# A product-key layer's gated one-hot matrices, stored token by token instead of row by row

## The edit

`hw` is stored as (piece, token, y) where it was (piece, y, token). VectorE writes it through a rearranged view: its loop still goes over y and then the 16 tokens, the inputs are read as before, but neighbours in that order now land 32 elements (64 bytes) apart. A small matmul reads its 32 moving columns from neighbouring addresses where they stood 16 elements (32 bytes) apart. The weights `hx[:, :, t]` are read as before, 16 elements apart.

```diff
-        hots = [(a.take(P, TB, dtype=F16), a.take(YC, TB, dtype=F16), a.take(PIECES, YC, TB, dtype=F16))
+        hots = [(a.take(P, TB, dtype=F16), a.take(YC, TB, dtype=F16), a.take(PIECES, TB, YC, dtype=F16))
                 for _ in range(2)]
...
                 for i in range(PIECES):
-                    ins_ = V.tensor_tensor(hw[:, i], hy, spread(entT_w[:, i, tt], 1, YC), ALU.mult)
+                    ins_ = V.tensor_tensor(hw[:, i].rearrange("p t j -> p j t"), hy, spread(entT_w[:, i, tt], 1, YC), ALU.mult)
...
                 for t in range(TB):
                     for i in range(PIECES):
-                        last = nc.tensor.matmul(B[n % 4][:, t * YC:(t + 1) * YC], hx[:, :, t], hw[:, i, :, t],
+                        last = nc.tensor.matmul(B[n % 4][:, t * YC:(t + 1) * YC], hx[:, :, t], hw[:, i, t, :],
                                                 start=(i == 0), stop=(i == PIECES - 1))
```

## The computation

```python
def _L0_ffn_ref(x, gamma, wq, keys, table_down, table_up):
    HEADS, NUM_KEYS, TOPK = 8, 64, 16          # 64 * 64 rows in each table, D = 256
    ...
    indices = ...                               # 8 heads x 16 rows chosen for each token
    scores = ...                                # their 8 x 16 scores
    wd = table_down[indices]
    wu = table_up[indices]
    h = jnp.einsum('bnd,bnhkd->bnhk', xn, wd)
    h = jax.nn.gelu(h, approximate=False) * jax.nn.softmax(scores, axis=-1)
    out = jnp.einsum('bnhk,bnhkd->bnd', h, wu)
    return out
```

## Where the time went without the edit

| | |
|---|---|
| median of three runs | 2806.66 us (2804.62 to 2811.67) |
| profiled execution: its time, its span | 2802.77 us, 2800.9 us |
| busy: TensorE matmul, VectorE, ScalarE, GpSimd | 2172.5, 1772.3, 525.7, 404.1 us |
| line 1448, small matmuls, 4096 of them: busy, idle just before | 291.8 us, 31.8 us in 36 waits, all for line 1358 |
| line 1358, pieces of `hw`, 256 of them: shortest, median, longest | 415, 424, 429 ns |
| line 1338, grid product: VectorE's idle time before it | 90.9 us in 87 waits, all for line 1448 |
| granted TensorE clock from 413.7 to 444.7 us (first blocks of the first sequence) | 0.50 |
| granted TensorE clock from 450 to 480 us (later blocks, with the up table) | 1.00 |

### Profiler output for the unedited kernel

The page is one execution under the profiler, slowest core; times in us unless marked ns, Lnnn a source line. Parts: engine busy times, 40 slices in busy tenths (PEclk is TensorE's granted clock), DMA queues, the critical chain, the costliest instruction groups (busy, mean ns, idle before and its releaser), DMA issues. The chain is left out here.

```text
span 2800.9 us, 36936 instructions
## 1 busy us (share of the span) xinstructions
PE 2172.5 (78%) x13236; PEld 1647.6 (59%) x13236; DVE 1772.3 (63%) x5848; ACT 525.7 (19%) x941; POOL 404.1 (14%) x352
## 2 busy tenths in 40 slices
PE   5895919986986829986986559878968289869997
PEld 3792418844872329655853259546934179458886
DVE  4795898434884997345877997228867985322221
ACT  2221300022222300112222200113223100212221
POOL 2120000121210000211300000230300000234443
PEclk9696958987796959976888759876979679779999
DMA  7200110104000110104000110131001010148886
GB/s 191 49 1 0 53 44 18 36 26 71 9 1 0 53 60 1 41 26 73 1 1 23 31 61 1 40 73 27 1 1 38 15 61 1 40 112 212 217 213 164
DMA packets 159242, 146.18 MB, mean 52 GB/s; under 512 B 102702, under 2 KB 134226, under 8 KB 156962
## 3 DMA queue, kind: packets, MB, share of 16 engines
q1 hardware_dynamic: 114658, 74.25, 10.5%
q10 hardware_dynamic: 26752, 49.89, 5.8%
q0 software_dynamic: 17664, 19.80, 4.2%
HBM read 121.54 MB, written 24.46 MB: 52 GB/s over the span
## 5 line engine op out<-in xcount | busy, mean ns | idle before, releaser
L1448 PE MATMUL bank<-arena 128*128 128x32 f16 x4096 | 291.8, 249 | 31.8 <-DVE arena L1358 31.8
L1448 PEld LDWEIGHTS bank<-arena 128*128 128x128 f16 x4096 | 285.0, 158 | 47.9 <-DVE arena L1358 23.8
L532 POOL DMA_INDIRECT arena<-in_emb,id_row x80 | 77.6, 970 | 1485.4 <-PE bank L1433 1458.7
L1433 PE MATMUL bank<-arena 128*128 128x256 f32 x1024 | 249.7, 394 | 0.0
L1411 PE MATMUL bank<-xT,arena 128*128 128x512 f32 x512 | 221.7, 592 | 0.0
L1433 PEld LDWEIGHTS bank<-arena 128*128 128x128 f32 x1024 | 193.8, 197 | 23.2
L1418 PE MATMUL bank<-ident,arena 128*128 128x128 f32 x48 | 12.3, 429 | 219.3 <-DVE arena L1318 112.8
L1031 DVE SCALAR_TENSOR_TENSOR arena<-arena,long_w 128x512 f32<-128x512 f32 x248 | 180.7, 788 | 0.0
L1208 POOL TENSOR_TENSOR arena<-arena,level_mask 128x512 f32<-128x512 f32 x96 | 114.5, 1204 | 435.4 <-ACT arena L921 288.8
L1842 DVE TENSOR_SCALAR arena<-bank,arena 128x256 f32<-128x256 f32 x76 | 37.8, 539 | 217.4 <-PE bank L1784 217.4
L1411 PEld LDWEIGHTS bank<-xT,arena 128*128 128x128 f32 x512 | 97.2, 190 | 122.5 <-issue 113.9
(11 more groups left out here) (356 smaller groups left out, 4090.2 us busy)
## 6 DMA issues: line engine op xcount, KB each, us to landing
arena<-in_W ACTq DMA_DIRECT2D x76, 512.0 KB, 4.2
arena<-in_fir_long SPq DMA_DIRECT2D x8, 2048.0 KB, 23.8
arena<-in_downT SPq DMA_DIRECT2D x64, 256.0 KB, 2.6
arena<-in_up SPq DMA_DIRECT2D x16, 1024.0 KB, 7.9
arena<-rows_d ACTq DMA_DIRECT2D x38, 256.0 KB, 3.8
arena<-in_W SPq DMA_DIRECT2D x8, 1024.0 KB, 6.3
rows_d<-arena SPq DMA_DIRECT2D x15, 256.0 KB, 4.1
arena<-in_wq SPq DMA_DIRECT2D x1, 2048.0 KB, 8.3
```

The source lines that it names most:

```text
L532: nc.gpsimd.indirect_dma_start(rows[:, t, EMB_AT[i]:EMB_AT[i] + EMB[i]], None, ins[f"emb{i}"], bass.IndirectOffsetOnAxis(ap=id_row[:, i, t ...
L1433: last = nc.tensor.matmul(B[6 + t % 2][:, 0:D], grid[:, j, t * P:(t + 1) * P], tab_u[:, j, :], start=(j == 0), stop=(j == XC - 1))
L1448: last = nc.tensor.matmul(B[n % 4][:, t * YC:(t + 1) * YC], hx[:, :, t], hw[:, i, :, t], start=(i == 0), stop=(i == PIECES - 1))
```

## A guess before measuring

VectorE was taken to bound blocks 0 to 9 and TensorE the later ones. VectorE's 40 x 0.53 = 21 us, nothing from the matmuls, less a few us for slack at the start, gave 2826 us, range 2785 to 2834.

## Measured

Change in run time: +13.4%.

The changed kernel takes 3184.03 us (3182.16 to 3187.19, 4 runs) against 2806.71 us for the kernel before (4 runs): ratio 1.1343, interval 1.1323 to 1.1362. It is 377 us slower. The profiled execution has a span of 3182.0 us against 2800.9 us.

What follows compares the result with a forecast made beforehand.

Steps and rivals of the forecast that it cites:

- the price of the stepped write: Pieces of hw on VectorE: output in 64-byte steps adds 0.265 us a piece, 0.53 us a block.
- the loss of the double pace: Pieces of hw on VectorE: drop to the float32 product's pace, 689 ns for 512 elements against 424 ns.
- In the later blocks the idle time takes it in: Blocks with up matmuls: VectorE's idle 0.93 us absorbs the added 0.53 us a block.
- The mechanism of the early blocks: Blocks 0 to 9: VectorE sets the pace, so its added 0.53 us a block is on the path, 21 us.
- The matmuls: Small matmuls on TensorE: remain near 72 ns each, as the weight reads stay as they are.
- its rival: Later blocks: moving reads share the limit, a small matmul takes about 56 ns, 42 us back, 2785 us; chance of faster 0.29.

## Looking back

### Why the prediction was wrong

**The step that failed is the price of the stepped write.** The prediction took a piece of hw (the product that writes 512 float16 elements in 64-byte steps, two to a block) from 0.42 us to 0.69 us, the pace of a float32 product over a PSUM bank in the trace before. It took 2.49 us: 2.07 us more where 0.27 us was forecast. The float32 product shows only the loss of the double pace, by which 512 float16 elements over neighbours take 0.42 us and not 0.69 us: it reads its bank in steps, but its output runs over neighbours of 4 bytes. No row that it read from the trace before had a 2-byte output in steps, and the prediction should have said that its price was unbounded there.

**The main cause of the 377 us is VectorE's write, alone.** Its two pieces took 4.60 us of each block in place of 0.76 us. With the stepped write kept and the small matmuls reading their old addresses the kernel took 3191.4 us, against 3184.0 us with the whole change and 2801.6 us for the kernel before on that chip. With the new layout kept and the same product written to neighbours, its input being read in steps of 32 bytes, a piece took 1.07 us and the kernel 2875.6 us. With hy, the numbers it is compared with and hw all stored token by token, so that VectorE makes hy and hw over neighbours, but for one input that repeats in the innermost loop, a piece took 0.69 us and the kernel 2820.8 us.

**It is neither the double pace nor the number 64.** By itself, the product took 0.43 us to neighbours, 0.72 us in steps of 4 bytes, 1.28 us in steps of 8, and 2.3 to 2.6 us in all seven steps tried from 16 to 256 bytes, 68 among them. The loss of the double pace, which the prediction had right, is the first 0.30 us of this. The Trainium skill says in "Vector Engine (DVE) Microarchitecture Reference" (5.1 Performance modes) that a product of two tensors makes two elements a cycle only with 2-byte elements and a step of 1 in every operand; the 0.72 us at 4 bytes agrees. The rest is a price for each hop, and it is at its full height once the step is 16 bytes: a float32 output took 0.69 us to neighbours and in steps of 8 bytes alike, and 1.06 us in steps of 16. A float32 element written every 64 bytes cost 1.02 us, a float16 one 2.38 us, a pair of float16 neighbours 0.59 us and four neighbours 0.43 us. Two products over neighbours, 512 elements in 424 ns and 2048 in 1218 ns, leave a fixed 0.16 us an operation (the prediction had 0.15 us); with that taken off, a hop of 64 bytes costs 1.7 ns when it brings one whole word, both for float32 ((1016 - 159) / 512) and for pairs ((592 - 159) / 256), and 4.3 ns when it brings half a word ((2378 - 159) / 512). The Trainium skill's "Vector Engine (DVE) Microarchitecture Reference" (5.2 Measured stream behaviour on trn2) says that a port keeps its full rate only for runs of at least two neighbouring 4-byte words, and has 2.50 ns an element for an output of 4-byte elements in steps of 24 words. The free runs of four float16 and the cost of single words at 16 bytes and more agree with the first; the free float32 output in steps of 8 bytes does not, and there the measurement decides. By the second a piece would be an estimated 1.4 us, and the measured 2.4 to 2.5 us decides: that page's measurement is of whole words, and whole words took 1.7 ns here in steps of 16 and of 32 words (24 were not tried with float32). Why half a word costs more than a whole one is not shown by any run here.

**"In the later blocks the idle time takes it in" fell with the size.** So the prediction had it for the blocks in which TensorE also has up matmuls to do. VectorE had 0.93 us of slack in a later block, enough for 0.53 us. The two pieces grew from 0.76 us to 4.60 us, so VectorE became the bound in all 32 blocks: 6.61 us in place of 2.87 us in the ten early ones, 6.64 us in place of 3.88 us in the 22 later ones, 392 us in four sequences by this sum, with 393 us measured in the four product-key stages of the profiled executions and 377 us between the medians of the whole kernel. The mechanism of the early blocks, that VectorE's time is on the path there, was right.

**The matmuls were judged nearly right.** The prediction left a small matmul at 72 ns; its rival had 56 ns with neighbouring moving columns, worth 42 us. The kernel with everything stored token by token shows it, as its later blocks run at the full clock with TensorE on the path: 32 small matmuls went from 2.26 to 2.10 us and a later block from 3.88 to 3.75 us, 4 ns for each matmul and 11 us in all. (From the first small matmul to the first up matmul the 32 took 2.08 us and then 1.94 us, so their pace is 65 and 61 ns; the 72 ns of the prediction also hold the end of the last one.) So the moving reads do have a part in the limit, a small one. The Trainium skill's "SBUF — State Buffer" (The DMA port swizzle) says that each access to a new 16-byte line pays a penalty. The 4 ns are the most that the runs show of it: 32 moving columns of 2 bytes then lie in 64 bytes in place of 1024, while the 128 weights keep their steps of 32 bytes. In the changed kernel even that gain was off the path, since TensorE waited 0.8 to 4.4 us ahead of a block for VectorE.

**A consequence nearly all off the path.** TensorE's granted clock from 450 to 620 us of the trace after was 0.65 on average, where it was 1.00 from 450 to 480 us before: in this stretch TensorE had an idle gap in each block, and it was at its 1.2 GHz level for more than half of the time. An up matmul's median went from 379 to 634 ns. As VectorE set the pace this cost nothing in the blocks. Behind the last block, where the remaining up matmuls (80 records) are on the path, they took 19.6 us in the first and the fourth sequence and 17.5 us, as in the kernel before, in the other two: 4 us in all.

**A near hit by luck.** The kernel with everything stored token by token takes 2820.8 us, close to the 2826 us predicted, and in it a piece does run at 0.69 us. But three operations of a block slowed down there and not two, 32 us in the early blocks where 21 us was forecast, and the matmuls gave back 11 us where the forecast had nothing. What this kernel bears out is the way of adding up: the sum gives +21 us, and the four product-key stages of this kernel took 18 us more than before.

### What to carry to other kernels

A transposing write of 16-bit elements on VectorE is priced by the hop: in steps of 16 bytes or more about 4.3 ns for each 2-byte element that lands alone (1.1 ns in steps of 4 bytes, 2.2 ns in steps of 8), eight times the 0.52 ns of neighbours. Put the step on the read (1.07 us here against 2.49 us), or keep runs of four 16-bit elements together (0.43 us), before giving a matmul neatly packed columns that are worth 4 ns each time. When a forecast needs the price of an access pattern that no row of the trace has, take the nearest row as a lower bound and widen the range upwards.

### What the runs showed of the hardware that was not expected

- Half words are dearer than words: 512 elements every 64 bytes took 2378 ns as float16 and 1016 ns as float32.
- A step of 8 bytes is free for float32 outputs (692 ns, as for neighbours), and costs float16 ones 1283 ns; 16 bytes cost float32 1056 ns.
- The operation behind a write in 64-byte steps is longer, too: the grid product (line 1338), which reads and writes what it did before, took 890 ns in the median in place of 691 ns. It starts 0.38 us before the write's recorded end, so that this may be waiting for it; in the kernels whose pieces took 0.69 and 1.07 us it took 683 and 680 ns.
- An input that repeats one float16 element in the innermost loop keeps a product of two tensors at the single pace (688 ns against 424 ns), though the output and the other input run over neighbours. The Trainium skill's "Vector Engine (DVE) Microarchitecture Reference" (5.1 Performance modes) reports the same for one element read 16 times.
- 32 small matmuls take 2.31 us at the half clock and 2.26 us at the full one, and with neighbouring moving columns 2.17 us and 2.10 us: their pace hardly depends on the array's clock here.
